# K's halves and sum one step later, x ahead of K in four opening steps, weight squares summed ahead of rounding

## The diff under test

In the opening, the second half of the K tile's matmuls is put behind the transposes of the next tile; x_hi and x_lo have a semaphore each. Steps 0 to 3 do no rounding of weights; K's halves and sum move from step t-1 to t-2, the loads of q come ahead of u, and g behind x of tile 7. VectorE normalises tiles 0 to 5, with their shifts computed together later. Inside gate and up of the first chunk the sums of squares stand ahead of the rounding, and blocks of the down weight are rounded in gates 8 to 11, instead of after them.

```diff
-ROUND_K = [0, 0, 1, 0, 1, 0, 1, 0, 1, 0, 0, 0, 1, 1, 1, 1]
-ROUND_POST = [4]
-ROUND_GU = [2, 0, 2, 2, 2, 2, 2, 0, 2, 0, 2, 0]
-ROUND_Q = [0, 2, 0, 2]
-ROUND_END = [4]
+ROUND_K = [0, 0, 0, 0, 0, 0, 0, 1, 1, 1, 0, 1, 1, 1, 1, 1]
+ROUND_POST = [2, 2]
+ROUND_GU = [2, 0, 2, 2, 2, 2, 2, 0, 2, 2, 2, 2]
+ROUND_Q = [2, 0, 2, 0]
-UP_K = [0, 1, 1, 0, 1, 0, 0, 1, 0, 0, 0, 1, 1, 1, 1, 2]
+UP_K = [0, 0, 0, 0, 0, 0, 1, 1, 1, 1, 0, 1, 1, 1, 1, 2]
-UP_GU = [1, 1, 2, 2, 2, 2, 0, 2, 0, 2, 0, 0]
-UP_Q = [1] * KC
-UP_END = [4]
+UP_GU = [1, 1, 2, 2, 2, 2, 0, 2, 2, 2, 2, 2]
+UP_Q = [2, 0, 0, 0]
...
 # sync: order of loads
-            load_piece(("g", 0))
             sp.dma_start(cost, cos_t).then_inc(table_t_landed, 16)
...
             load_x(6)
+            load_piece(("q", 0))
+            load_x(7)
+            load_piece(("g", 0))
+            load_x(8)
             load_piece(("u", 0))
-            load_x(7)
-            load_piece(("q", 0))
-            load_x(8)
...
 # scalar
-            evacuate_turned(0, 0, 1)
-            weight_high("k", 0, 1)
-            evacuate_turned(0, 1, 2)
-            weight_high("k", 1, KC)
+            sum_squares("k", KC - 1)
+            evacuate_turned(0)
+            weight_high("k")
             xn_high(1)
+            evacuate_turned(1)
             xn_high(2)
-            evacuate_turned(1)
-            for t in range(NT):
+            for t in range(EARLY):
+                square_k(t)
+                if t == 2:
+                    k_high(0)
+                evacuate_turned(t + 2)
+                xn_high(t + LAG)
...
+            for t in range(EARLY + 1, NT):
                 scale_up(blocks_of(UP, t))
                 square_k(t)
-                if t:
-                    k_high(t - 1)
+                k_high(t - 2)
...
 # vector, in gate_up
-                        quantise(blocks_of(ROUND, POST + i))
                         if i == 2:
                             add_squares("f1")
                         if i == 6:
                             add_squares("f2")
+                        quantise(blocks_of(ROUND, POST + i))
...
 # vector, opening
-            for t in range(NT):
+            for t in range(EARLY):
+                take_k(t)
+                xn_low(t + 2)
+                statistics(t + TPC)
+                normalise(t + LAG)
+                if t == 2:
+                    k_low(0)
+                    add_k(0)
...
+            for t in range(EARLY + 1, NT):
...
-                if t:
-                    k_low(t - 1)
-                    add_k(t - 1)
+                k_low(t - 2)
+                add_k(t - 2)
...
 # tensor, k_tile
+                    products(dst[:, :], [(hi[k], w_hi[k])], k == 0, False)
+                if t == 0:
+                    pe.wait_ge(xt_lo_ready, t + 1)
+                    products(dst[:, :], list(zip(lo, w_hi)), False, False)
+                    transposes(t + 1)
+                    for k in range(KC):
                         pe.wait_ge(w_lo_ready, k + 1)
+                        last = products(dst[:, :], [(hi[k], w_lo[k])], False, k == KC - 1)
+                else:
+                    products(dst[:, :], list(zip(hi, w_lo)), False, False)
+                    if t <= EARLY:
+                        transposes(t + 1)
+                    pe.wait_ge(xt_lo_ready, t + 1)
+                    last = products(dst[:, :], list(zip(lo, w_hi)), False, True)
```

More of the change, by code:

```diff
@@ L50 @@
 LAG = 3
-ROUND_K = [0, 0, 1, 0, 1, 0, 1, 0, 1, 0, 0, 0, 1, 1, 1, 1]
-ROUND_POST = [4]
-ROUND_GU = [2, 0, 2, 2, 2, 2, 2, 0, 2, 0, 2, 0]
-ROUND_Q = [0, 2, 0, 2]
-ROUND_END = [4]
+BY_DVE = 6
+EARLY = 3
+ROUND_K = [0, 0, 0, 0, 0, 0, 0, 1, 1, 1, 0, 1, 1, 1, 1, 1]
+ROUND_POST = [2, 2]
+ROUND_GU = [2, 0, 2, 2, 2, 2, 2, 0, 2, 2, 2, 2]
+ROUND_Q = [2, 0, 2, 0]
 POST = NT + len(ROUND_POST)
-ROUND = ROUND_K + ROUND_POST + ROUND_GU + ROUND_Q + ROUND_END
-UP_K = [0, 1, 1, 0, 1, 0, 0, 1, 0, 0, 0, 1, 1, 1, 1, 2]
+ROUND = ROUND_K + ROUND_POST + ROUND_GU + ROUND_Q
+UP_K = [0, 0, 0, 0, 0, 0, 1, 1, 1, 1, 0, 1, 1, 1, 1, 2]
 UP_POST = [2, 2, 0, 0]
-UP_GU = [1, 1, 2, 2, 2, 2, 0, 2, 0, 2, 0, 0]
-UP_Q = [1] * KC
-UP_END = [4]
-UP = UP_K + UP_POST + UP_GU + UP_Q + UP_END
+UP_GU = [1, 1, 2, 2, 2, 2, 0, 2, 2, 2, 2, 2]
+UP_Q = [2, 0, 0, 0]
+UP = UP_K + UP_POST + UP_GU + UP_Q
 def blocks_of(counts, step):
@@ L211, in build @@
         shift_ready = sem("shift_ready")
+        late_shift_ready = sem("late_shift_ready")
         xn_by_act = sem("xn_by_act")
@@ L216, in build @@
         turned = sem("turned")
-        xt_ready = sem("xt_ready")
+        xt_hi_ready = sem("xt_hi_ready")
+        xt_lo_ready = sem("xt_lo_ready")
         a_full = sem("a_full")
@@ L280, in normal_by_dve @@
         def normal_by_dve(t):
-            return 1 <= t <= 5
+            return t < BY_DVE
         def wait_normal(eng, t):
@@ L443, in rsqrt_var @@
                 pool.tensor_tensor(rstd[:, t:t + 1], veps[:, t:t + 1], mhalf[:, 0:1], ALU.pow).then_inc(rstd_ready, 1)
-                shift_of(t)
             def norms(t):
@@ L454, in norms @@
                     pool.tensor_tensor(roots[:, :, c], roots_in[:, :, c], mhalf[:, :], ALU.pow).then_inc(rstd_ready, 1)
-                    shift_of(c)
+                    if normal_by_dve(c):
+                        pool.wait_ge(rstd_ready, c + 1)
+                    else:
+                        shift_of(c)
                 else:
@@ L468, in rotate_k @@
                     pool.wait_ge(k_rotated, 2 * t)
-                    pool.wait_ge(k_added, t)
+                    if t >= 2:
+                        pool.wait_ge(k_added, t - 1)
                 pool.wait_ge(k_ready, t + 1)
@@ L532, in _ @@
                 rsqrt_var(t)
-            for t in range(NT):
-                if t:
+            rotate_k(0)
+            norms(0)
+            for t in range(1, NT):
+                if t >= 2:
                     rotate_k(t - 1)
@@ L563, in xn_high @@
                     return
-                act.wait_ge(shift_ready, t + 1)
+                act.wait_ge(shift_ready, t - BY_DVE + 1)
                 act.wait_ge(stats_ready, t + 1)
@@ L570, in xn_high, with evacuate_turned @@
                                      bias=shift[:, t:t + 1], scale=rstd[:, t:t + 1]).then_inc(xn_by_act, 1)
-            def evacuate_turned(t, h0=0, h1=2):
+            def evacuate_turned(t):
                 act.wait_ge(turned, t + 1)
                 j, c = t // TPC, (t % TPC) * P
[L575 to L579, removed]
+                nc.scalar.activation(xt_hi[:, j, :, c:c + P], turn[:, 0, :, :], ACT.Copy).then_inc(xt_hi_ready, 1)
+                nc.scalar.activation(xt_lo[:, j, :, c:c + P], turn[:, 1, :, :], ACT.Copy).then_inc(xt_lo_ready, 1)
             def sum_squares(kind, k):
@@ L604, in weight_high @@
                 act.wait_ge(scale_ready, SPLIT.index(kind) + 1)
-                act.wait_ge(split_squares_ready, {"k": 1, "q": 5, "o": 9}[kind])
+                act.wait_ge(split_squares_ready, {"k": 2, "q": 6, "o": 10}[kind])
                 for k in range(k0, k1):
@@ L684, in shift_x @@
                     wait_converted(act, ("o", 0))
-                    act.wait_ge(shift_ready, NT)
+                    act.wait_ge(shift_ready, NT - BY_DVE)
+                    act.wait_ge(late_shift_ready, 1)
                 if t >= TPC:
@@ L696, in _ @@
             xn_high(0)
-            evacuate_turned(0, 0, 1)
-            weight_high("k", 0, 1)
-            evacuate_turned(0, 1, 2)
-            weight_high("k", 1, KC)
+            sum_squares("k", KC - 1)
+            evacuate_turned(0)
+            weight_high("k")
             xn_high(1)
+            evacuate_turned(1)
             xn_high(2)
-            evacuate_turned(1)
-            for t in range(NT):
+            for t in range(EARLY):
[4 more added lines that the diff above has]
+                xn_high(t + LAG)
+            square_k(EARLY)
+            k_high(EARLY - 2)
+            evacuate_turned(EARLY + 2)
+            xn_high(EARLY + LAG)
+            sum_squares("q", 0)
+            for t in range(EARLY + 1, NT):
                 if t + LAG < NT:
@@ L708, in _ @@
                 square_k(t)
-                if t:
-                    k_high(t - 1)
+                k_high(t - 2)
                 if t + 2 < NT:
                     evacuate_turned(t + 2)
-                if 3 <= t < 3 + KC:
+                if 4 <= t < 3 + KC:
                     sum_squares("q", t - 3)
@@ L716, in _ @@
                     weight_high("q", t - 10, t - 9)
-            k_high(NT - 1)
+            k_high(NT - 2)
             for m in range(KC):
@@ L720, in _ @@
                 scale_up(blocks_of(UP, NT + m))
+                if m == 0:
+                    k_high(NT - 1)
             for j in range(NCH):
@@ L727, in _ @@
                             scale_up(blocks_of(UP, NT + KC + IB + m))
-                            if m == 1:
-                                scale_down(0)
+                            if m < 2:
```

(84 more changed lines are left out.)

## The computation

```python
xn = layernorm(x)                                  # (2, 1024, 512)
Q, K, V = split(xn @ W_in.T + b_in)                # 512 each
Q, K = rope(Q, 256), rope(K, 256)
A = sum_over_tokens(K / max(norm(K), 1e-12) * V)   # (2, 512)
s = (A * Q) @ W_out.T + b_out + xn
qmm = lambda v, w, scale: (v @ fp8_e4m3(w)) * scale
g = silu(qmm(silu(qmm(xn, gate_w, gs)) * qmm(xn, up_w, us), down_w, ds))   # inner width 1536
out = x + s * g
```

## The kernel as it stood

| what | value |
|---|---|
| time, median of 3 | 460.04 us (459.19 to 460.67) |
| profiled execution, its span | 459.05 us, 457.3 us |
| TensorE matmul busy | 431.8 us (94%) |
| VectorE busy | 247.6 us (54%) |
| ScalarE busy | 215.7 us (47%) |
| GpSimd busy | 180.6 us (39%) |

### Its profile

How to read it: one execution, slowest core, us unless ns; L and a number is a source line. 1 busy time by engine, 2 the same in 40 slices (tenths; PEclk the granted TensorE clock), 3 DMA queues, 4 the chain that set the end, 5 groups by cost and what they waited for, 6 DMA issues and landing times.

```text
span 457.3 us, 5802 instructions
## 1 busy us (share of the span) xinstructions
PE 431.8 (94%) x2082; PEld 201.2 (44%) x2090; DVE 247.6 (54%) x401; ACT 215.7 (47%) x395; POOL 180.6 (39%) x212
## 2 busy tenths in 40 slices
PE   1759999999998999899999999999999999999997
PEld 1324454444543444344444444444444444444444
DVE  5866888875978995855345201434640134454215
ACT  4578787864666756761344341023435111354310
POOL 3488788875742336716100091220006413000641
PEclk9998999999998999999999999999999999999999
DMA  8852128005112322023200000140000006000002
GB/s 276 273 195 110 27 66 231 1 2 183 36 58 92 102 84 92 1 92 103 82 1 0 1 1 0 48 137 1 1 0 1 0 1 183 1 0 0 2 0 94
DMA packets 15581, 29.50 MB, mean 65 GB/s; under 512 B 1728, under 2 KB 1984, under 8 KB 15552
## 3 DMA queue, kind: packets, MB, share of 16 engines
q1 hardware_dynamic: 15552, 29.12, 19.2%
HBM read 24.92 MB, written 4.19 MB: 64 GB/s over the span
## 4 chain that ended last, share of the span: by engine, by line
PE 62%; ACT 2%; DVE 1%; issue 1%; DVEq 0%; ACTq 0%
PE ring_b L1182 24%; PE ring_a L1182 21%; PE ring_b L1254 9%; PE ring_b L1253 8%; ACT yy L598 1%; ACT wd L614 1%; ACT wo_hi L585 1%; DVE wd L878 0%; DVE msum L874 0%; PE sums L1166 0%; DVE yy L1040 0%; DVE yy L1044 0%; DVE wu L878 0%; DVE ssqp L787 0%; DVEq L873 0%
## 5 line engine op out<-in xcount | busy, mean ns | idle before, releaser
L661 ACT ACTIVATE work<-ring_a,ngs 128x512 f32<-128x512 f32 x48 | 33.0, 687 | 115.1 <-PE ring_a L1182 115.0
L1182 PE MATMUL ring_b<-xt_hi,wu 128*128 128x512 f16 x192 | 73.3, 382 | 0.1
L1182 PE MATMUL ring_a<-xt_lo,wg 128*128 128x512 f16 x192 | 73.3, 382 | 0.0
L1182 PE MATMUL ring_b<-xt_lo,wu 128*128 128x512 f16 x192 | 73.2, 382 | 0.0
L1182 PE MATMUL ring_a<-xt_hi,wg 128*128 128x512 f16 x192 | 73.2, 381 | 0.0
L1254 PE MATMUL ring_b<-wd,fu 128*128 128x512 bf16 x192 | 72.8, 379 | 0.4
L1253 PE MATMUL ring_b<-wd,fu 128*128 128x512 bf16 x184 | 69.7, 379 | 1.5 <-ACT wd L614 1.5
L976 DVE TENSOR_TENSOR fu<-work,fu 128x512 f16<-128x512 f32 x36 | 24.9, 693 | 63.8 <-ACT fu L667 63.8
L1011 DVE TENSOR_TENSOR raw<-ring_b,ds_row 128x512 f32<-128x512 f32 x16 | 10.9, 690 | 70.4 <-PE ring_b L1254 70.4
L1182 PE MATMUL ring_b<-fu 128*128 128x512 f16 x192 | 45.3, 387 | 0.0
L493 POOL TENSOR_TENSOR qtmp<-x_in,cosf 128x512 f32<-128x512 f32 x4 | 6.1, 1529 | 96.9 <-ACT x_in L640 96.9
(11 more groups left out here) (142 smaller groups left out, 790.7 us busy)
## 6 DMA issues: line engine op xcount, KB each, us to landing
x_in<-x SPq DMA_DIRECT2D x16, 256.0 KB, 2.7
raw<-x SPq DMA_DIRECT2D x16, 256.0 KB, 2.7
out<-yy SPq DMA_DIRECT2D x15, 256.0 KB, 2.1
raw<-gate_w SPq DMA_DIRECT2D x3, 1024.0 KB, 7.3
raw<-up_w SPq DMA_DIRECT2D x3, 1024.0 KB, 5.3
raw<-down_w SPq DMA_DIRECT2D x3, 1024.0 KB, 5.1
raw<-w_qk_t SPq DMA_DIRECT2D x4, 256.0 KB, 4.1
raw<-w_qk_t SPq DMA_DIRECT2D x1, 1024.0 KB, 5.3
```

Of the source, the lines that this page charges most:

```text
L661: nc.scalar.activation(silu_g[:, n % 2, :], ring_a[a % NA][:, :], ACT.Silu, scale=ngs[:, i:i + 1])\
L1182: last = pe.matmul(dst, lhs, rhs, start=start and n == 0, stop=stop and n == len(terms) - 1)
```

## Measured

Faster: a run takes 1.3% less time than it did.

The changed kernel takes 453.62 us (453.39 to 454.06, 4 runs) beside 459.65 us for the kernel before; the ratio is 0.9867, with a 95% interval of 0.9847 to 0.9887. It is 6.0 us faster. Forecast were 13 us and a range up to 453.0 us. The profiled execution has a span of 451.9 us; TensorE's matmuls are busy 429.2 us of it, VectorE 253.1 us, ScalarE 215.2 us, GpSimd 178.9 us.

A forecast was written before the change was run, and what follows sets the result against it. The prediction took TensorE to set the time, with gains only where it waits or runs at half clock: 7 + 1 + 4.1 + 0.6 + 1.5 - 1 = 13.2 us, so 447.0 us, range 443.5 to 453.0 us.

The forecast's parts named there:

- The opening: Before the first gram matmuls: fewer TensorE waits for evacuated xt_lo and less half clock, 7 us, plus 1 us from splitting K's matmuls.
- the split: Opening: putting the second half of the first K tile's matmuls later should give about 1 us more.
- The sums of squares for f1: Third gate, first chunk: summing ahead of rounding removes TensorE's 2.22 us wait and the half clock behind it, 4.1 us.
- the half clock behind it: Matmuls behind the wait at f1's sums run at 0.63 us each; put at 1.9 us for some nine of them.
- The sums for f2: Seventh gate, first chunk: summing ahead of rounding perhaps saves 0.6 us.
- The down product's wait: First down product: TensorE waits 1.5 us for the scaled weight; earlier rounding should remove it.
- VectorE's extra load: Gates 8 to 11: two added double roundings of some 2 to 4 us nearly fill VectorE's steps; 1 us taken back.
- The danger named for the other side: K's halves reach gram matmuls late, some 1.2 us wait in 13 steps, near 463 us; slower by over 0.3% given 0.07.

## Afterwards

### Why the prediction was wrong

The main cause: in the first chunk's gates VectorE set the pace, not TensorE, and part of its time was lost beside GpSimd. From the third gate's product to the twelfth's VectorE of the changed kernel needs 40.54 us (129.60 to 170.14 us) without idle time, in a stretch where nine gates of TensorE take 31 us (9 x 16 matmuls at 0.215 us). With GpSimd's subtraction there (it makes the low half of the gate product) cut to 32 of 512 columns VectorE needs 33.24 us, TensorE's waits in the gates and the query fall from 6.8 to 0.4 us, and the kernel takes 446.35 us in place of 453.62 us. The columns left out are part of the result, so this measures the cause and is no gain to keep.

Lines of the kernel before on which the readings below rest: VectorE's products of the third and the twelfth gate (37.05 us apart), a rounding's second half, and the sums of f2.

```profile
136.12 0.75 DVE L970 SCALAR_TENSOR_TENSOR work<-ring_b,nus,work 128x512 f32<-128x512 f32 x1 [2.21 <-PE ring_b L1182]
...
145.28 1.23 DVE L878 SCALAR_TENSOR_TENSOR wg<-yy,msum 128x1024 f16<-128x1024 bf16 x1
...
158.34 0.38 PE L1166 MATMUL sums<-ssqp,ones 128*128 128x2 f32 x2 [0.55 <-DVE ssqp L787]
...
173.17 0.75 DVE L970 SCALAR_TENSOR_TENSOR work<-ring_b,nus,work 128x512 f32<-128x512 f32 x1
```

- **The opening, forecast as 8 us (less waiting for evacuated tiles, less half clock, the first K tile's matmuls split): right.** Alone it took the kernel from 459.12 to 451.82 us, 7.3 us. TensorE's wait for evacuated tiles fell from 6.6 to 0.6 us, the half clock behind the longest wait went (twelve matmuls in 2.76 in place of 3.98 us), and small waits of 0.9, 0.7 and 0.6 us came in their place. What the split brought by itself, forecast as 1 us, was not measured.
- **The sums of squares for f1 set ahead of a rounding, in the third gate, forecast as 4.1 us: this step failed.** The prediction took a wait of 2.22 us and the half clock behind it as what the order of two VectorE instructions cost. The wait did vanish, but with only the sums for f1 and f2 moved the kernel took 459.07 us (ratio 0.9995): VectorE needed 37.20 us from the third gate's product to the twelfth's where it had needed 37.05 us, and TensorE waited 2.40 us at the next sums instead, again with half clock. The wait was where TensorE let VectorE catch up.
- **The sums for f2, in the seventh gate, forecast as 0.6 us: the sign was wrong.** The wait of 0.55 us grew to 2.41 us, for that reason.
- **The down product's wait, 1.5 us: it went, and was replaced.** Two waits of 1.25 and 1.39 us came up in the query. With the down weight's blocks put back behind the gates they were gone and the 1.46 us were back, at the same time (452.41 us, ratio 0.9864 beside 0.9867).
- **VectorE's extra load, two more double roundings in gates 8 to 11 (the last four of 0 to 11), forecast as 1 us: the term was mis-sized.** With the down blocks put back VectorE needed 37.31 us from the third gate's product to the twelfth's, with them 40.54 us: 3.2 us more. The prediction saw that these four gates would be nearly full, but not that VectorE was behind from the third gate on.
- **The time lost beside GpSimd: no term of the sum.** The prediction's rows had a rounding's second half of 2.00 us, and the same trace has others of 1.23 us (the line at 145.28 us); it did not ask why. In the changed kernel seven second halves take some 2.0 in place of 1.23 us (7 x 0.77 us) and two scalings 1.13 in place of 0.23 us (2 x 0.9 us): 7.2 us.
- **The danger named for the other side, K's halves reaching the gram late: it came once,** as a wait of 0.9 us at the first gram.

Why two instructions get in each other's way: in the changed kernel the rounding starts at 142.92 us with GpSimd's subtraction running from 142.50 to 143.84 us and takes 2.01 us; with GpSimd idle the same takes 1.23 us. It repeats because a VectorE without idle time locks the order: gate product, then ScalarE's copy, which waits for that product (1.78 us idle before 141.73 us), then GpSimd's subtraction, which so starts 1.55 to 1.62 us after the product (142.50 after 140.95 us, 146.47 after 144.85 us), just before the rounding's second half is due, 1.96 or 1.97 us after it. In the kernel before, the wait at f1 let VectorE catch up; ScalarE's copies in the next gates waited for TensorE and not for VectorE, the subtraction came later, and the second halves of the next four roundings took 1.22 or 1.23 us each. With the new opening and the wait at f1 left in they did so too; with the wait taken away, in the kernel before as in the changed one, they took 2.0 us again from the fifth gate on. The kernel before lost time beside GpSimd as well, but less: six instructions in the same stretch were 4.5 us longer than their short forms (two second halves of 2.00 and 2.07 us, two first halves of 1.52 and 2.10 us, two scalings of the query, 1.58 and 1.65 us beside 0.75 us), and VectorE had 1.5 us of idle time; there the narrow subtraction brought 2.9 us, not 7.3 us. The Trainium skill says, in GPSIMD Engine Reference, section 8 (Key points), that GpSimd shares its SBUF interfaces with VectorE and that this meets VectorE instructions in a two-port mode or with two SBUF inputs. The trace agrees, with 2.01 beside 1.23 us for the rounding, which reads two SBUF tensors; the page gives no size for it. No run here separates these interfaces from something else that the two engines might share.

What stays open is whether the gate part costs time by itself (451.82 us without it, 453.62 us with it, intervals of the ratios overlapping), and what the sums ahead would bring with VectorE free: 456.6 and 455.23 us, without and with them and both with the narrow subtraction, do not settle it.

### What to carry to other kernels

Before a wait of the busiest engine is counted as a gain, add up the engine that it waits for, over the whole stage and not over one step: if that engine has little or no idle time there (1.5 us here), the wait will stand somewhere else. When one instruction shows two durations in a trace (1.23 and 2.00 us), look at what the neighbouring engines do at that moment, because taking waits away can make the longer one the rule.

### What the runs showed of the hardware

A VectorE instruction of four columns took 1.13 in place of 0.23 us beside a GpSimd instruction, and ended within 0.03 us of it (138.12 and 138.09 us): it looks like waiting for the other to end, not like sharing at half speed. The one that starts second is the longer one: where GpSimd's subtraction started behind a rounding's second half (125.77 and 125.51 us), the rounding took 1.23 us and the subtraction 1.98 in place of 1.16 us.

In these traces TensorE's clock did not follow the length of the last wait alone. After 2.41 us of idle time at 147.9 us the changed kernel kept a granted clock of 1.00, the level of 2.4 GHz, and the next matmuls kept 0.38 us; after 2.40 us in the kernel with only the sums moved the granted clock was 0.64 on the mean of the next 4.6 us, and matmuls took 0.63 us, the level of 1.2 GHz. The wait in the first was followed by another of 1.19 us, still without a fall:

```profile
149.40:154.00 4.60, 2.55 (x12) 1.15 (x13) 4.50 (x6) 2.94 (x5) 1.41 (x1) 1.00 0.00 0
```

The window of the changed kernel shows TensorE busy 2.55 of 4.60 us at a clock of 1.00. Executions of one kernel differ too: with only the sums moved, the mean granted clock over the span was 1.00 in one execution of ten (457.37 us) and 0.992 or 0.993 in the others (458.33 to 459.78 us). So the half clock behind a wait is read from one execution, and the 1.9 us that the prediction put on it need not come back in another place or another execution.
